# First chunk of a cross-attention: order of the first query halves, scores and block-diagonal keys

## The diff under test

PE transposes the first half of the rows before the first K projection, projects only the first half of the queries before the first scores, and the second half after them. The scores of tile 1 are written to banks 6 and 7 (`score_banks`), no longer to banks 0 and 1, and do not wait for the subtraction of tile 0. ACT copies the late half of the keys of chunk 0 once to `kraw`, and POOL sets them in place with four `tensor_scalar`; POOL also clears `vbd` and writes its ones, which DVE did. ACT copies V out after the first exponential. On POOL, the split of `Wout` and the root for chunk 1 now stand ahead of the first `split`. The DMAs are issued in another order, and the mask and the cosines have semaphores of their own. The two hunks that declare semaphores (`s_causal` and `s_cos` for `s_const`, and `p1_kl`) are left out here.

```diff
--- before.py
+++ after.py
@@ -316,6 +318,9 @@
         x_d = x.rearrange("(t p) c -> p t c", p=P)
         out_d = out.rearrange("(t p) c -> p t c", p=P)
 
+        def score_banks(c, j):
+            return 6 if c == 0 and j == 1 else 0
+
         def has(c, o):
 
 
@@ -441,19 +446,20 @@
             sp.dma_start(xwq_raw, k_on_p(x_wqT)).then_inc(s_wq, 16)
             sp.dma_start(xres[:, 2:CT, :], x_d[:, 2:CT, :]).then_inc(s_x[0], 16)
             sp.wait_ge(s_ident, 16)
-            for dst, src in ((causal, c_causal), (cosq, c_cosq), (cosk, c_cosk)):
-                sp.dma_start(dst[:, :], src).then_inc(s_const, 16)
+            sp.dma_start(causal[:, :], c_causal).then_inc(s_causal, 16)
+            load_x(1)
+            for m in range(KD):
+                sp.dma_start(xwout_raw[m * SQ:(m + 1) * SQ, :, :],
+                             x_woutT.rearrange("(m r c) n -> m c r n", r=2, m=KD)[m]).then_inc(s_wout, 16)
             for h in range(2):
                 for m in range(KD):
                     sp.dma_start(xwv[h * L:(h + 1) * L, :].rearrange("p (r m c) -> p m r c", r=2, m=KD)[:, m, :, :],
                                  x_wvT[:, m * P:(m + 1) * P].rearrange("l (r c) -> l r c", r=2)).then_inc(s_wv, 16)
-            load_x(1)
             load_ctx(1)
             load_piece(0)
             load_piece(1)
-            for m in range(KD):
-                sp.dma_start(xwout_raw[m * SQ:(m + 1) * SQ, :, :],
-                             x_woutT.rearrange("(m r c) n -> m c r n", r=2, m=KD)[m]).then_inc(s_wout, 16)
+            for dst, src in ((cosq, c_cosq), (cosk, c_cosk)):
+                sp.dma_start(dst[:, :], src).then_inc(s_cos, 16)
             load_x(2)
             for c in range(1, CHUNKS):
                 for i in range(max(2, CHUNK_PIECES * c - 6), CHUNK_PIECES * c - 1):
@@ -504,6 +510,18 @@
                 pool.wait_ge(ready, 1)
                 two = slice(2 * half, 2 * half + 2)
                 nc.gpsimd.tensor_tensor(rstd[:, 0, two], veps[:, 0, two], power[:, 0:2], ALU.pow).then_inc(done, 1)
+            pool.wait_ge(s_set_dve, 2)
+            nc.gpsimd.memset(vbd[:, :, :, :, :], 0.0).then_inc(s_vone, 1)
+            pool.wait_ge(s_vone, 1)
+            nc.gpsimd.memset(vbd[0:SQ, :, :, 0, XD:XV], 1.0).then_inc(s_vone, 1)
+            pool.wait_ge(s_vone, 2)
+            nc.gpsimd.memset(vbd[SQ:P, :, :, 1, XD:XV], 1.0).then_inc(s_vone, 1)
+            pool.wait_ge(s_vone, 3)
+            pool.wait_ge(p1_ke, 1)
+            for h in range(HQ):
+                nc.gpsimd.tensor_scalar(kbd[:, 0, CB // 2:CB, :, h, :], kraw[:, CB // 2:CB, :, :], own[:, h:h + 1], 0.0,
+                                        ALU.mult, ALU.add).then_inc(p1_kl, 1)
+            pool.wait_ge(p1_kl, HQ)
             def split_wout():
                 pool.wait_ge(s_wout, 16 * KD)
                 nc.gpsimd.tensor_scalar(xwout_hi[:, :, :], xwout_raw, 1.0, 0.0, ALU.mult,
@@ -512,18 +530,20 @@
                 nc.gpsimd.tensor_tensor(xwout_lo, xwout_raw, f32(xwout_hi[:, :, :]),
                                         ALU.subtract).then_inc(s_wosplit, 1)
 
+            split_wout()
             for c in range(CHUNKS):
+                if c == 0:
+                    inv_root(0, 1, 2)
                 for i in range(CHUNK_PIECES):
                     if i == 1 and c + 1 == CHUNKS:
                         pool.wait_ge(p2_hn, CT)
                     if c * CHUNK_PIECES + i == N_ATT - 2:
                         pool.wait_ge(p1_y, TILES)
                     split(c * CHUNK_PIECES + i)
-                    if i == (1 if c == 0 else 0) and c + 1 < CHUNKS:
-                        inv_root(0, c + 1, max(2 * c, 1) + 1)
+                    if i == 0 and 1 <= c < CHUNKS - 1:
+                        inv_root(0, c + 1, 2 * c + 1)
+                    if i == 0 and c + 1 < CHUNKS:
                         pool.wait_ge(p1_hn, (c + 2) * CT)
-                        if c == 0:
-                            split_wout()
                     if i == 3 and c == 1:
                         inv_root(1, 0, 4)
 
@@ -626,6 +646,8 @@
 
             def k_front(c):
                 act.wait_ge(p1_k, c + 1)
+                if c == 1:
+                    act.wait_ge(p1_kl, HQ)
                 if c >= 2:
                     for half in range(2):
                         act.wait_ge(p1_kbd[half], (c - 1) * OCT * 16)
@@ -637,7 +659,7 @@
                 if has(c, -1):
                     act.wait_ge(p1_o, c * CT)
                 else:
-                    act.wait_ge(s_vone, 2)
+                    act.wait_ge(s_vone, 3)
                 for e in range(2):
                     rows = slice(e * SQ, (e + 1) * SQ)
                     last = nc.scalar.copy(
@@ -682,7 +704,7 @@
                         h_front_2(0, banks=2)
                     if j == 3 and more:
                         q_front(c + 1)
-                    if j == 0 and has(c, -1):
+                    if j == 0:
                         v_front(c)
 
             def first_h(half, turned, done):
@@ -698,17 +720,17 @@
 
             act.wait_ge(s_wq, 16)
             nc.scalar.copy(xwq_hi[:, :, :], xwq_raw).then_inc(s_wqhi, 1)
+            early, late = slice(0, CB // 2), slice(CB // 2, CB)
+            first_h(0, p1_hT0, p1_hi0)
             act.wait_ge(s_own, 1)
             act.wait_ge(p1_k, 1)
-            early, late = slice(0, CB // 2), slice(CB // 2, CB)
             k_heads(0, 4, early, (0, 1))
-            first_h(0, p1_hT0, p1_hi0)
             first_h(1, p1_hT, p1_hi)
             k_heads(0, 4, early, (2, 3)).then_inc(p1_ke0, 1)
             first_q(0, p1_q0, p1_qe0)
+            nc.scalar.copy(kraw[:, late, :, :].rearrange("p b m k -> p m b k"),
+                           bank(4, 2).rearrange("p (m b k) -> p m b k", m=KD, b=CB)[:, :, late, :]).then_inc(p1_ke, 1)
             first_q(1, p1_q, p1_qe)
-            k_heads(0, 4, late, range(HQ)).then_inc(p1_ke, 1)
-            v_front(0, banks=2)
             phase_1(0, True)
             for it in range(1, CHUNKS - 1):
                 phase_1(it, True)
@@ -942,7 +964,7 @@
                 for j in range(CT):
                     n, i = c * CT + j, j % 2
                     s = sc_sb[:, i, :].rearrange("p (h k) -> p h k", h=XH)
-                    ps = bank(0, 2).rearrange("p (h k) -> p h k", h=XH)
+                    ps = bank(score_banks(c, j), 2).rearrange("p (h k) -> p h k", h=XH)
                     dve.wait_ge(p1_s, n + 1)
                     nc.vector.tensor_reduce(small[:, i, :], ps, AX.X, ALU.max).then_inc(p1_mx, 1)
                     if has(c, j - 2):
@@ -970,6 +992,8 @@
                         normalise(1, 0, p2_hn)
                     if j == 1 and not more:
                         low_half(p2_hi, p2_lo, 2, 0)
+                    if j == 2 and not more:
+                        dve.wait_ge(s_cos, 16 * 2)
                     if j >= 2 and not more:
                         evacuate_k(0, j - 2, banks=2)
                     if j == 3 and c == 1:
@@ -1006,20 +1030,16 @@
             dve.wait_ge(s_ident, 16)
             nc.vector.tensor_reduce(own[:, :], ident[:, :].rearrange("p (m h d) -> p h m d", m=KD, h=HQ),
                                     AX.XY, ALU.add).then_inc(s_own, 1)
+            first_low(0, p1_hi0, p1_lo0)
+            first_normalise(1, s_rstd)
             dve.wait_ge(s_wqhi, 1)
             nc.vector.tensor_tensor(xwq_lo[:, :, :], xwq_raw, f32(xwq_hi[:, :, :]),
                                     ALU.subtract).then_inc(s_set_dve, 2)
-            first_normalise(1, s_rstd)
-            first_low(0, p1_hi0, p1_lo0)
-            first_low(1, p1_hi, p1_lo)
             nc.vector.tensor_copy(ident_bf[:, :], ident[:, :])
-            dve.wait_ge(s_const, 16 * 3)
+            dve.wait_ge(s_causal, 16)
             nc.vector.tensor_copy(causal_bf[:, :].rearrange("p (h k) -> p h k", h=OCT),
                                   causal[:, :].unsqueeze(1).to_broadcast([P, OCT, SQ])).then_inc(s_set_dve, 1)
-            nc.vector.memset(vbd[:, :, :, :, :], 0.0).then_inc(s_vone, 1)
-            dve.wait_ge(s_vone, 1)
-            nc.vector.memset(vbd[0:SQ, :, :, 0, XD:XV], 1.0)
-            nc.vector.memset(vbd[SQ:P, :, :, 1, XD:XV], 1.0).then_inc(s_vone, 1)
+            first_low(1, p1_hi, p1_lo)
             phase_1(0, True)
             for it in range(1, CHUNKS - 1):
                 phase_1(it, True)
@@ -1319,7 +1339,7 @@
                 if has(c, o - 1):
                     pe.wait_ge(p1_pe, n)
                 else:
-                    pe.wait_ge(p1_ve, 1)
+                    pe.wait_ge(p1_ke, 1)
                 for g in range(OCT):
                     last = transpose(psum[:, 4 + g // 4, (g % 4) * P:(g % 4 + 1) * P],
                                      sc_sb[:, o % 2, g * P:(g + 1) * P], ident[:, :])
@@ -1332,6 +1352,8 @@
                     pe.wait_ge(p1_ve, c + 1)
                 if has(c, o - 1):
                     pe.wait_ge(p1_on, n)
+                elif c == 0:
```

(26 more changed lines are left out.)

## What the kernel has to compute

```python
# x (32, 64, 256), ctx (32, 1601, 64); 16 heads of 16
def xattn(q, latent_kv, Wq, Wkv_expand, Wout):
    qp = q @ Wq.T
    kv = latent_kv @ Wkv_expand.T
    k, v = jnp.split(kv, 2, axis=-1)
    ...                                     # split into 16 heads
    scores = jnp.einsum('bhqd,bhkd->bhqk', qh, kh) * inv_sqrt_d
    causal = jnp.tril(jnp.ones((sq, sk), dtype=bool))
    scores = jnp.where(causal, scores, jnp.finfo(scores.dtype).min)
    attn = jax.nn.softmax(scores, axis=-1)
    out = jnp.einsum('bhqk,bhkd->bhqd', attn, vh)
    ...
    return out @ Wout.T

x = x + xattn(layernorm(x), ctx, ...)       # "phase 1"
x = x + attn(layernorm(x), ...)             # "phase 2"
x = x + ffn(x, ...)                         # "phase 3"
```

## Baseline

| what | value |
| --- | --- |
| time, median of 3 runs (lowest to highest) | 486.57 us (486.06 to 486.67) |
| time of the profiled execution | 484.87 us |
| its span in the trace | 483.1 us |
| PE busy | 467.9 us (97%) |
| PEld busy | 383.7 us (79%) |
| DVE busy | 391.7 us (81%) |
| ACT busy | 209.6 us (43%) |
| POOL busy | 200.4 us (41%) |
| chain that ended last, by engine | PE 86%; POOL 3%; issue 3%; DVE 3%; ACT 2%; DMA 1% |
| granted TensorE clock | 9 tenths or more in all 40 slices |

### One profiled run, no edit

The page is one execution under the profiler, slowest core; times in us unless marked ns, Lnnn a source line. Parts: engine busy times, 40 slices in busy tenths (PEclk is TensorE's granted clock), DMA queues, the critical chain, the costliest instruction groups (busy, mean ns, idle before and its releaser), DMA issues.

```text
span 483.1 us, 11158 instructions
## 1 busy us (share of the span) xinstructions
PE 467.9 (97%) x4672; PEld 383.7 (79%) x4672; DVE 391.7 (81%) x808; ACT 209.6 (43%) x316; POOL 200.4 (41%) x192
## 2 busy tenths in 40 slices
PE   8799999999999999999999999999999999998995
PEld 3577767777788888888888888888888888875564
DVE  5778797775888887878987678899686898799995
ACT  4666556642562331232222333234133222658885
POOL 4343435052000399999540400042400014527896
PEclk9999999999999999999999999999999999999999
DMA  4734343420430011112000000000000000000112
GB/s 120 200 59 141 69 105 74 130 89 1 132 110 1 1 45 43 45 45 56 1 2 2 1 1 0 1 1 2 1 1 1 1 1 1 1 1 23 40 39 78
DMA packets 21346, 20.15 MB, mean 42 GB/s; under 512 B 9136, under 2 KB 17200, under 8 KB 21296
## 3 DMA queue, kind: packets, MB, share of 16 engines
q1 hardware_dynamic: 20832, 18.98, 14.0%
q10 hardware_dynamic: 464, 0.46, 0.3%
HBM read 15.76 MB, written 2.10 MB: 37 GB/s over the span
## 4 chain that ended last, share of the span: by engine, by line
PE 86%; POOL 3%; issue 3%; DVE 3%; ACT 2%; DMA 1%; ACTq 0%; POOLq 0%; DVEq 0%
PE psum L1271 11%; PE psum L1273 10%; PE psum L1272 10%; PE psum L1533 8%; PE psum L396 7%; PE psum L1638 7%; PE psum L1535 6%; PE psum L1537 6%; PE psum L1520 6%; PE psum L1337 3%; PE psum L1558 3%; PE psum L1427 2%; PE psum L1603 2%; ACT pT_sb L662 1%; PE psum L393 1%
## 5 line engine op out<-in xcount | busy, mean ns | idle before, releaser
L1533 PE MATMUL psum<-wo_hi,oT_hi 128*128 128x256 f32 x256 | 77.6, 303 | 0.0
L727 ACT CAST oT_hi<-psum 128x512 fp32r<-128x512 f32 x64 | 34.4, 589 | 95.3 <-PE psum L1520 95.3
L1537 PE MATMUL psum<-wo_hi,oT_lo 128*128 128x256 f32 x256 | 72.0, 281 | 0.0
L1535 PE MATMUL psum<-wo_lo,oT_hi 128*128 128x256 f32 x256 | 72.0, 281 | 0.0
L490 POOL TENSOR_TENSOR rstd<-veps,power 128x4 f32<-128x4 f32 (+1 forms) x11 | 13.8, 1255 | 101.1 <-DVE mv L878 93.6
L831 ACT CAST pT_hi<-psum 128x512 fp32r<-128x512 f32 x32 | 18.8, 587 | 79.3 <-PE psum L396 79.3
L1533 PEld LDWEIGHTS psum<-wo_hi,oT_hi 128*128 128x128 f32 x256 | 48.1, 188 | 4.6
L1271 PE MATMUL psum<-hT_hi,wq_hi 128*128 128x512 f32 x128 | 50.9, 398 | 0.3 <-DVE kT L929 0.3
L1272 PE MATMUL psum<-hT_hi,wq_lo 128*128 128x512 f32 x128 | 50.1, 391 | 0.0
L1273 PE MATMUL psum<-hT_lo,wq_hi 128*128 128x512 f32 x128 | 50.1, 391 | 0.0
L935 DVE TENSOR_TENSOR qT_sb<-psum,cosq 128x512 f32<-128x512 f32 x64 | 43.7, 683 | 7.3 <-PE psum L1273 7.1
(11 more groups left out here) (166 smaller groups left out, 1166.1 us busy)
## 6 DMA issues: line engine op xcount, KB each, us to landing
stage<-a_wq SPq DMA_DIRECT2D x8, 256.0 KB, 3.1
stage<-a_wo SPq DMA_DIRECT2D x8, 256.0 KB, 2.7
wgv<-f_wgvT SPq DMA_DIRECT2D x4, 512.0 KB, 3.8
stage<-f_wgvT SPq DMA_DIRECT2D x8, 256.0 KB, 2.6
out<-xres SPq DMA_DIRECT2D x16, 128.0 KB, 1.7
xres<-x SPq DMA_DIRECT2D x3, 512.0 KB, 4.9
kbd<-kraw SPq DMA_DIRECT2D x48, 32.0 KB, 2.1
wdown<-f_woutT SPq DMA_DIRECT2D x4, 256.0 KB, 4.2
```

Of the source, the lines that this page charges most:

```text
L727: nc.scalar.copy(o_rows(oT_hi, s, e), bank(4 + e).rearrange("p (t h q) -> p t h q", t=2, h=GH)).then_inc(p2_oh, 1)
L1533: nc.tensor.matmul(y, oT_hi[:, s, h, cs], wo_hi[:, a, :], start=a == 0 and t % 2 == 0, stop=False, skip_group_check=True)
L1535: nc.tensor.matmul(y, oT_hi[:, s, h, cs], wo_lo[:, a, :], start=False, stop=False, skip_group_check=True)
L1537: last = nc.tensor.matmul(y, oT_lo[:, s, h, cs], wo_hi[:, a, :], start=False, stop=a == AH - 1, skip_group_check=True)
```

## A guess before measuring

The prediction took PE, busy 97% of the span, to bound the kernel, with waits in the first 23 us; 486.57 - 1.4 gave 485.2 us, range 484.3 to 486.4.

## Timing with the edit

Run time stayed within half a per cent, up by 0.29%.

The change made the kernel slightly slower. Over 20 executions each, it takes 487.49 us (median; 486.4 to 489.32) where the kernel before takes 486.48 us (485.5 to 487.82): a ratio of 1.0029, 95% interval 1.0017 to 1.004. That is about 1.4 us lost by the ratio; the two medians themselves lie 1.01 us apart. The profiled execution is among the longest of its kernel (489.18 us; span 487.4 us), while that of before is among the shortest of its own (484.87 us), so the two traces lie 4.3 us apart and overstate the median difference.

A forecast was written before the change was run, and what follows sets the result against it.

The forecast's parts named there:

- The gain at the start: In the first 23 us, where PE waits for short steps of other engines: 1.4 us saved by the first product with V.
- the first scores: Chunk 0's start: with the second half of the queries behind them, they start near 13.4 us, not 15.29, 1.9 us earlier.
- the exponential: ACT, chunk 0: with the subtraction ending near 17.2 us, it takes 17.3 to 18.35, ahead of the two V copies.
- the lead at the first product with V: PE, chunk 0: this product starts at about 21.5 us and not at 22.93, 1.4 us earlier.
- the separate banks: Second scores in other banks, chunk 0: save nothing more, since V's copy, not the subtraction, ends last there.
- The late start of the key transfers: SyncE, chunk 1: transfers stand behind loads waiting for GpSimd's first weight pieces, starting at 27.8 us, not 25.76.
- the scores of chunk 1 would hardly feel it: Chunk 1's first scores: the first eight key transfers land at about 35.3 us, wanted at 35.6.
- the sum: Whole kernel: 486.57 - 1.4 = 485.2 us.
- whatever it takes off there shifts all that follows, because no fixed deadline stands later: Everything after the first 23 us: time saved at the start, put at 1.4 us, carries through to the end.
- SyncE's late queue: Chunk 1's key transfers: starting at 31 us, scores wait some 3 us, time 488.2; slower by over 0.2% given chance 0.08.

## Review

### Why the prediction was wrong

The forecast was 485.2 us and faster; the change is 0.29% slower (0.17 to 0.4%), at 487.49 us against 486.48.

**The main cause: a wait in GpSimd's queue that moved ahead of one weight split.** The change lets GpSimd wait for chunk 1's normalised rows before its second weight split instead of behind it, so that split ends at 27.05 us and not at 23.21. SyncE loads the next piece of the weights (piece 3, counted from 0) only when that split is done, and everything else it issues stands behind that load: the keys of chunk 1, two context loads, a load of `x`, and then piece 4 (41.92 us, 38.71 before). GpSimd, in its turn, has the root for chunk 2 (a 1 us instruction that makes `rstd` from the row statistics) behind the splits of pieces 4 and 5; it ended at 50.95 us and not at 48.64, and TensorE, which was 1.12 us ahead, stood idle 2.02 us. Shown from both sides: with that wait put back and everything else of the change kept, the kernel takes 484.28 us against 485.76 for the kernel before on the same chip, 0.34% faster; with root, wait and the split of `Wout` moved ahead of the second split in the kernel before, and nothing of the change's work at the start, it takes 490.73 us, 1.0% slower.

**What was right.** The gain at the start: half the queries first lets the first scores start at 13.44 us (forecast 13.4, before 15.29), and the exponential at 17.30 (forecast 17.3), which no longer waits for V's copies; the lead at the first product with V is 1.11 us, forecast 1.4. The difference, 0.29 us, is a wait that the separate banks brought with them, where the prediction had put the banks at nothing: that product writes bank 6, where the second tile's scores now lie, and so waits for their subtraction. The late start of the key transfers was also foreseen (27.8 us, measured 27.52), and that the scores of chunk 1 would hardly feel it: they start at 35.86, still 1.12 us ahead. With the wait put back the kernel gains 1.48 us by the medians, close to the forecast 1.4, but in the traces it is only 0.91 us ahead at chunk 2, so this nearness doesn't confirm the sum.

**The step that failed** is "whatever it takes off there shifts all that follows, because no fixed deadline stands later". There was such a deadline, the root for chunk 2, and the change itself moved it from 48.64 to 50.95 us. The prediction named SyncE's late queue as the way to lose, but followed it only to its next consumer, the keys. With the late keys kept and the root alone moved ahead of GpSimd's fifth split the kernel takes 485.25 us, 0.17% faster than before: the keys were not what hurt, the root behind the pieces was. Its slack could be read in the trace of before: DVE normalised chunk 2's rows from 48.68, straight behind the root at 48.64 (and behind its own work, which ended at 48.66), and TensorE took them at 50.49. In the changed kernel TensorE starts 0.56 us behind DVE's first row tile; by that, an estimate, it could have started at 49.24 before, which leaves 1.25 us of slack. A root 2.31 us later and a TensorE 1.12 us earlier take 3.43 us out of it, so some 2.2 us of stall are left; 2.02 were measured. GpSimd's row for the split of piece 4 says idle 11.67 us for a DMA, which by itself looks like an engine with time to spare; what it had no time to spare for was the small instruction behind the splits.

**Why 2 us of idle time cost more.** Between the scores of chunk 1's tile 2 and the first of chunk 2 the traced execution loses 5.2 us: 9.32 + 8.68 us where the kernel before takes 5.58 + 7.22. The idle time is 2.0 of it. Late rows also push DVE's and ACT's work for the same tile back: with root, wait and the split of `Wout` moved ahead in the kernel before, at full clock in the traced execution, the two intervals are 7.99 and 8.21 us, 3.4 us too long. The rest, some 1.8 us, is put down to TensorE's clock, at 0.57 from 52 to 60 us behind the idle time. The changed kernel with its idle time filled, at full clock too, agrees: 8.38 and 8.22 us, 3.8 us too long, with its rows taken 0.3 us later behind the scores than in the changed kernel. With the idle time filled by matmuls whose result is overwritten, none of 11 executions has a mean clock under 0.999, where 7 of the changed kernel's 20 have 0.992 or 0.993 and 4 more have 0.996; those 7 have a median of 489.2 us, the other 13 one of 487.15. The Trainium skill names the mechanism: "TensorE: Matmul & The Clock Gate", Part 1, has a gate that lets through half of the pulses after the array has been idle and all of them when it is busy. The traces agree with its two levels (0.57 over 8 us is mostly the lower one); that an idle time of 2.0 us can be enough is what the changed kernel's trace shows, and not the page. The same idle time left the clock alone in the traced execution of the kernel before with the early wait (2.00 us idle, 1.00 from 52 to 68 us), so the idle time makes the fall possible and not certain. The lower clock isn't the main cause: filled up, the kernel still takes 487.01 us, 0.27% more than the kernel before.

**What stays open.** Why the 16 key transfers took SyncE 12.44 us and not 10.99, with two of them at 1.6 and 1.7 us and not 0.60 (the kernel before has one of 1.24), was not tried; these 1.45 us are nearly half of piece 4's delay. Nor was why the kernel before itself varies by 2.1 us over 24 executions while the changed one with the wait put back stays within 1.0 us over 8; that the root of the kernel before is now and then late too would fit, but only one execution of it was traced.

### What to carry to other kernels

When a wait or an instruction moves in the queue of an engine that looks idle, follow every queue that it feeds to its end, across engines: here GpSimd's split released SyncE's load, behind 19 more transfers stood the next piece, and behind the splits of that piece and the following one a 1 us root that TensorE needed. For each small instruction that the critical engine waits on, read in the trace since when its inputs had been ready (43.86 us in the kernel before) and when it ended (48.64); if the gap is the queue and not the data, its slack goes away with any delay of that queue, and with any gain elsewhere. A gain at the start is also a claim on everything that ran beside it.

### What was not expected of the hardware

DVE's normalising instructions (SBUF to SBUF, 128x256, f32) take about 0.41 us each when GpSimd doesn't run, and can take much longer beside it. In the changed kernel with the root for chunk 2 moved ahead of the fifth split, four of them beside GpSimd's splits took 402, 558 (median) and up to 1443 ns. The instruction's summary there (duration ns min/median/max, first and last start us):

```profile
L907 DVE TENSOR_SCALAR hn<-xres,mv,rstd x4: 402/558/1443, 47.2 to 49.5; 128x256 f32<-128x256 f32 x4
```

In the changed kernel with the wait put back, one of four, beside the end of GpSimd's subtraction of 1.28 us, took 808 ns and the others 402:

```profile
L905 DVE TENSOR_SCALAR hn<-xres,mv,rstd x4: 402/402/808, 23.4 to 24.8; 128x256 f32<-128x256 f32 x4
```

The Trainium skill, "SBUF — State Buffer", section "SBUF: two separate sides", says that the two engines share a pair of ports which one of them holds for a whole instruction while the other blocks; for DVE it says so of instructions in a mode that uses both ports, or with two inputs in SBUF, and no row here shows the mode. These durations agree: each of the three long ones (0.71 and 1.44 us with the root moved, 0.81 us with the wait put back) ends 0.14 or 0.15 us behind the end of the GpSimd instruction beside it. That would also be a reason for GpSimd to wait for the rows before it goes on splitting, as the kernel does. Here the wait cost more than the contention: with the wait moved back the four took 1.78 us and not 1.38, and the interval from tile 3 of chunk 0 to chunk 1 grew from 7.40 to 7.80 us, but against the kernel before this one gained 0.34%, where the changed kernel lost 0.29%.
